# A recommender tower: pair sums in bursts of two groups instead of four, top-layer units spread over all bursts

### Which function is being tuned?

```python
e = jnp.stack([tbl_0[ids[:, 0]], ..., tbl_39[ids[:, 39]]], axis=1)
iidx, jidx = jnp.triu_indices(40, k=1)
z = jnp.einsum('bpd,pde,bpe->bp', e[:, iidx, :], bilinear_matrices, e[:, jidx, :])
h = jnp.concatenate([z, dense_ctx], axis=1)
h = jnp.maximum(h @ W_top1 + b_top1, 0.0)
h = jnp.maximum(h @ W_top2 + b_top2, 0.0)
y = h @ W_top3
```

### What does the change do?

Sums run in bursts of two groups at steps 3, 5, 7, ...; the constant `LEFT` keeps the three groups that are left for the next chunk the same. The 38 top-layer units of the middle chunks go to every odd step from 3 to 53, two or one at a time, ahead of that step's sums. `LAST_PART` and `EARLY_PART` stay on every fourth step.

```diff
-BURST = 4
+BURST = 2
+LEFT = (NG - 2) // BURST * BURST
...
-MLP_PART = dealt(MLP_UNITS, zip(range(3, NG, 4), (4, 3, 4, 3, 4, 3, 4, 3, 4, 4, 0, 2)))
+MLP_PART = dealt(MLP_UNITS, zip(range(3, NG, 2), (2, 2, 2, 1) * H1T + (1,) * (H1T * H2T + H2T)))
 LAST_PART = dealt(MLP_UNITS, zip(range(3, 28, 4), MLP_DEPTH))
...
                     if step == 1 and not first:
-                        for g in range(NG // BURST * BURST, NG):
+                        for g in range(LEFT, NG):
                             sum_pairs(c - 1, g, False)
                     if step % BURST == 1 and step > BURST:
                         for g in range(step - BURST - 1, step - 1):
...
             def last_mlp():
-                for g in range(NG // BURST * BURST, NG):
+                for g in range(LEFT, NG):
                     sum_pairs(CHUNKS - 1, g, False)
```

### What does the profiler show before the change?

The page is one execution under the profiler, slowest core; times in us unless marked ns, Lnnn a source line. Parts: engine busy times, 40 slices in busy tenths (PEclk is TensorE's granted clock), DMA queues, the critical chain, the costliest instruction groups (busy, mean ns, idle before and its releaser), DMA issues.

```text
span 766.6 us, 16562 instructions
## 1 busy us (share of the span) xinstructions
PE 662.6 (86%) x6160; PEld 486.1 (63%) x6160; DVE 588.6 (77%) x608; ACT 205.4 (27%) x461; POOL 495.8 (65%) x516
## 2 busy tenths in 40 slices
PE   0436778799998999799998999789998999899998
PEld 0324455567775777467775777557775777577775
DVE  2957888878886888768887788857888788866884
ACT  3323444114231224114141224103141134111101
POOL 5777777377767777577756777677765777576000
PEclk9857779999999999989999999989999999999999
DMA  8586325663235434352435534353434624352210
GB/s 210 150 210 176 94 68 154 205 177 109 84 98 164 130 86 137 105 159 79 104 95 156 150 85 130 102 148 96 111 96 137 164 74 124 110 155 60 76 42 1
DMA packets 85663, 92.22 MB, mean 120 GB/s; under 512 B 17480, under 2 KB 68432, under 8 KB 85584
## 3 DMA queue, kind: packets, MB, share of 16 engines
q1 hardware_dynamic: 66832, 75.26, 31.4%
q0 software_dynamic: 16384, 8.42, 7.4%
q10 hardware_dynamic: 2368, 7.44, 4.0%
HBM read 70.01 MB, written 21.05 MB: 119 GB/s over the span
## 4 chain that ended last, share of the span: by engine, by line
PE 68%; DVE 16%; issue 10%; DMA 3%; ACT 2%; DVEq 1%; SPq 0%; ACTq 0%
PE z_ps L457 26%; PE t_ps L443 23%; DVE prod L705 11%; PE mlp_ps L477 10%; PE hot_ps L428 3%; PE turn_ps L416 2%; DVE picked L689 2%; DMA qp_rows<-h 1%; DVE W L671 1%; ACT HL L582 1%; PE mlp_ps L492 1%; PE turn_ps L413 1%; PE hot_ps L492 1%; DMA s_rows<-HL 1%; DMA h<-in_hot_ids 0%
## 5 line engine op out<-in xcount | busy, mean ns | idle before, releaser
L385 POOL DMA_INDIRECT E<-in_tbl,idx x512 | 495.6, 968 | 209.4 <-issue 149.4
L705 DVE TENSOR_TENSOR prod<-t_ps,X 128x1024 f32<-128x1024 f32 (+1 forms) x440 | 500.2, 1171 | 81.9 <-PE t_ps L443 62.7
L443 PE MATMUL t_ps<-S,W 128*128 128x256 f32 x1680 | 287.8, 305 | 72.6 <-DVE prod L705 41.5
L443 PEld LDWEIGHTS t_ps<-S,W 128*128 128x128 f32 x1680 | 229.3, 195 | 131.6 <-DVE prod L705 67.8
L457 PE MATMUL z_ps<-prod,picks 128*32 128x256 f32 x3360 | 224.6, 398 | 0.1
L457 PEld LDWEIGHTS z_ps<-prod,picks 128*32 128x32 f32 x3360 | 106.9, 113 | 77.4 <-issue 11.0
L477 PE MATMUL mlp_ps<-z,stage 128*128 128x256 f32 x392 | 93.1, 379 | 0.0
L676 DVE TENSOR_TENSOR HL<-X,HL 128x256 fp32r<-128x256 f32 x80 | 34.1, 426 | 69.3 <-ACT HL L582 69.1
L579 ACT ACTIVATE X<-turn_ps 128x256 f32<-128x256 f32 x80 | 30.5, 381 | 211.8 <-PE turn_ps L416 202.1
L477 PEld LDWEIGHTS mlp_ps<-z,stage 128*128 128x128 f32 x392 | 70.7, 190 | 7.5
L590 ACT ACTIVATE apart<-qp,cols 128x256 f16<-128x256 f16 x112 | 50.7, 502 | 1.6 <-issue 0.5
(11 more groups left out here) (45 smaller groups left out, 146.2 us busy)
## 6 DMA issues: line engine op xcount, KB each, us to landing
S<-s_rows SPq DMA_DIRECT2D x320, 128.0 KB
s_rows<-HL SPq DMA_DIRECT2D x80, 256.0 KB
E<-in_tbl,idx POOLq DMA_INDIRECT x512
qp<-qp_rows SPq DMA_DIRECT2D x30, 256.0 KB, 3.6
stage<-in_m ACTq DMA_DIRECT2D x26, 240.0 KB, 4.7
stage<-in_w SPq DMA_DIRECT2D x1, 1792.0 KB, 8.6
z<-in_hot ACTq DMA_DIRECT2D x2, 512.0 KB, 6.5
dense<-in_dense SPq DMA_DIRECT2D x8, 128.0 KB
```

The costliest lines, as they stand in the source:

```text
L385: pool.indirect_dma_start(out=E[:, e % E_RING, bt, s * EMB:(s + 1) * EMB], out_offset=None, in_=tables[f], in_offset=bass.IndirectOffsetOn ...
L443: last = pe.matmul(t_ps[:, (g + par) % 2, a, :], W[:, end - P:end], S[:, S_SLOT[n], a, :], start=True, stop=True)
L705: nc.vector.tensor_tensor(prod[:, g % PROD_RING, 0:size, :], t_ps[:, (g + par) % 2, 0:size, :], X[:, x_slot(m, par), :].unsqueeze(1).broad ...
```

### How fast was the old version?

| what | value |
|---|---|
| median of 3 runs | 769.46 us (769.17 to 773.62) |
| the profiled execution's own time | 768.67 us |
| its span | 766.6 us |
| TensorE matmul busy | 662.6 us, 86% |
| VectorE busy | 588.6 us, 77% |
| ScalarE busy | 205.4 us, 27% |
| GpSimd busy | 495.8 us, 65% |
| granted TensorE clock, mean | 0.953 |
| first and last y of the seven chunks that L608 writes | 225.8 us, 717.2 us |

### What was expected?

TensorE was taken to set the pace where the change acts. From 769.5 us, -2 for six middle chunks and +4.5 for the last, with the first hardly moving, gave 772 us, no change, range 758 to 784.

### Did it help?

Slower: a run takes 0.93% more time than it did.

The changed kernel takes 774.68 us (median of 19 runs, 772.7 to 776.61) against 769.17 us (median of 19, 764.07 to 773.62) before: a ratio of 1.0093, 95% interval 1.0075 to 1.0111. It is slower by a little under 1%: 7.2 us by the ratio, 5.5 us by the two medians. The profiled execution took 773.27 us, its span is 771.2 us, TensorE is busy 88% and the mean granted clock is 0.971.

A forecast was written before the change was run, and what follows sets the result against it.

The forecast's parts named there:

- the last chunk, forecast as +4.5 us: Last chunk: units stay on every fourth step, where sums join them; 0.35 us lost for each of 13 pairs, +4.5 us.
- rounds without units that hold less work than two products: Last chunk: rounds between those with units hold only 2.0 us of TensorE's work against 2.34 us of products.
- the price of the bursts themselves: Middle chunks: 13 more bursts of sums at 0.1 to 0.3 us each, 1.3 to 3.9 us a chunk.
- The first chunk hardly moves: First chunk: paced by loading and splitting weights, so its time hardly changes; no term in the sum.
- -2 us, give or take some 9 over six chunks: Six middle chunks: each within about 1.5 us of before, either way; -2 us for all six in the likeliest case.
- the waits at the seam: Where two chunks meet: TensorE's waits for VectorE's products, about 3 us a chunk, mostly go.
- each added burst costs 0.1 to 0.3 us: Middle chunks: fixed time plus the change of operand on entering, 0.1 to 0.3 us for each of 13 more bursts.
- a gain of 0.3 us: Middle chunks at full clock: their part of the likeliest -2 us over six middle chunks.
- 81.9 us from chunk to chunk: Middle of the kernel: time from one chunk's y to the next, read from the profile before, 81.9 us.
- 0.1 us of fixed cost: Any burst of sums on TensorE: 0.45 us a group and 0.1 us fixed, from comparing two bursts.
- the three-group burst that it compared: Burst of sums at 414.61 to 416.03, 1.42 us, set against a four-group burst of 1.87 us.

### Why the prediction came out where it did

The forecast was 772 us, no change to speak of, in a range of 758 to 784; 774.7 us came, slower by 0.93% and clear of the noise. The size of the whole was near, but partly by luck: two mis-sized terms, one for the last chunk and one for the first, offset each other in part.

- **Main cause: the last chunk, forecast as +4.5 us, cost 10 to 12 us.** There the top-layer units (one matmul tile each) stayed on every fourth step while the sums moved to every second. TensorE then has too much work in one round of two steps and too little for VectorE's pace in the next, and each engine waits for the other in turn. With the last chunk alone back at bursts of four the kernel took 764.6 us, 10.1 less than changed, and the stretch of that chunk, from VectorE's taking the last z of the seventh chunk to its taking that of the eighth, went from 91.1 to 80.3 us, its value before. The forecast named the mechanism, rounds without units that hold less work than two products, but gave it 0.35 us in each of 13 pairs of rounds. With the units of that chunk dealt to every second step as well the kernel took 767.0 us; that stretch fell by 6.7 us to 84.4 us, or 0.5 us a pair. And the forecast left out here what it had counted for the middle chunks, the price of the bursts themselves: 4.1 us over the 80.3 us stayed in that run for 13 added bursts.
- **"The first chunk hardly moves" was wrong.** With bursts of two in that chunk alone the kernel took 765.1 us against 769.0 us before, 4 us less. The forecast took the loading and splitting of weights as the pace there. But the profile before shows a product held up by a burst. TensorE had stood idle for 2.46 us up to 91.82; its granted clock was 1.00 until 90 us and 0.50, that is 1.2 GHz, from 91 to 96 us. At that clock the four-group burst took 3.64 us instead of 1.93, and VectorE, whose next product needed the `prod` buffer of the burst's first group, sat idle for 2.18 us:

```profile
92.94 3.64 PE L457 MATMUL z_ps<-prod,picks 128*32 128x256 f32 x32
94.16 1.22 DVE L705 TENSOR_TENSOR prod<-t_ps,X 128x1024 f32<-128x1024 f32 x1 [2.18 <-PE z_ps L457]
```

  After the change the buffer has been summed a burst earlier, and the product of that step waits 0.29 us, for its transform:

```profile
91.33 1.22 DVE L706 TENSOR_TENSOR prod<-t_ps,X 128x1024 f32<-128x1024 f32 x1 [0.29 <-PE t_ps L444]
```

  Over the first chunk the waits of products for sums went from 3.5 us to none, and TensorE's for products from 15.9 to 9.4 us. That the gain lies in this chunk is shown by the run; how it splits between the buffers and the clock was not taken apart. The mean granted clock of this chunk was 0.85 to 0.89 in the four traces with short bursts in it and 0.83 and 0.84 in the two with long ones.
- **The middle chunks came out within what was allowed, with both sides of the sum, but not on the side that was thought likeliest.** The forecast was -2 us, give or take some 9 over six chunks: the waits at the seam mostly go, and each added burst costs 0.1 to 0.3 us. With these chunks alone changed the kernel took 770.5 us against 769.0 us, within the noise (+0.9 us by the ratio, -0.6 to +2.5). In four of them TensorE waited 13.1 us less for products and was busy 12.8 us longer, 0.25 us for each added burst. Two of the six ran at full clock in every trace, and took 85.2 us with short bursts and 84.5 us with long ones: a loss of 0.7 us, where a gain of 0.3 us had been thought likeliest. The forecast's 81.9 us from chunk to chunk was too short as well: the last of the y it was taken from comes early, as the last chunk's units are dealt to earlier steps. By VectorE's taking the last z, a middle chunk took 86.5 us on average. What wasn't foreseen is a new wait of up to 0.8 us per chunk: the first sums now come at step 3, before the last z of the chunk before has been taken out of the bank they write.
- **The price of a burst.** Transforms and units load 128x128 weights, sums 128x32. In the whole trace the idle time of weight loads for sums that waited for nothing that the profile shows rose from 11.0 us at 48 places to 43.3 us at 134. The Trainium skill, TensorEngine Tiling (Array Packing), Key Properties, says that changing the tiling mode, not just the tile, drains TensorE. The trace agrees in kind, and puts the whole cost of an added burst at 0.25 us (12.8 us over 52 in four middle chunks) to 0.32 us (4.1 us over 13 in the last chunk, with its units dealt evenly). That the change of shape makes up this cost is argued, as no run here changes the shape alone. The forecast's 0.1 to 0.3 us was near, but its 0.1 us of fixed cost came from a misreading: the three-group burst that it compared has 22 passes and not 24, as its last group has three tiles, and by passes the two bursts give some 0.4 us fixed, as an estimate.

### What carries over to other kernels?

When one stream of work on an engine is dealt more finely, look at every other stream dealt to the same slots: left on the old grid they pile up in half the slots and leave the other half short, and the two-deep buffer here did not bridge it (10 us lost in the last chunk). Cost each stage of the program by itself, the first and the last pass too: here a 4 us gain in one pass of eight hid part of a 10 us loss in another. Finer interleaving removed waits but paid 0.25 to 0.32 us for every added burst, so use it where waits are, not everywhere.

### What did the hardware show?

Dealing the same matmuls into more bursts has a price on TensorE that no idle row of a matmul shows: in four middle chunks they kept it busy for 332.8 us instead of 319.9 us once they came in about twice as many bursts. A wait for a ring buffer that was short in four middle chunks (0.6 us at most, with a granted clock of 0.96 to 1.00) was 2.2 us long where the burst ran at a clock of 0.50. Short bursts gained 4 us in the first chunk, where the clock was low, and nothing in the middle ones; no run changes the clock alone.
